# Expert results added in memory by the scatter, and the sums copied to the output

## What was changed

Each batch's sums are stored to an array `sums` in device memory as soon as they are there. The destination number of a row is now its token, and the scatter of a tile adds its results to `sums` instead of storing them. Both experts of a token thus add to the same row, so GpSimd waits, before the first tile of each expert, until all earlier scatters have landed. Result buffers are four instead of two. Idle tiles get 8 blocks of idle rows of their own, whose destinations lie behind the tokens in `sums`; these are filled with zeros at the start. At the end two queues copy half of `sums` each to `out`.

```diff
-    rows_in = nc.dram_tensor("rows_in", (IDLE_ROW + P, ROW), F32, kind="Internal").ap()
-    rows_out = nc.dram_tensor("rows_out", (RESULTS, D), F32, kind="Internal").ap()
+    IDLE = E
+    SLOTS = 4
+    rows_in = nc.dram_tensor("rows_in", (IDLE_ROW + IDLE * P, ROW), F32, kind="Internal").ap()
+    sums = nc.dram_tensor("sums", (TOKENS + (1 + IDLE) * P, D), F32, kind="Internal").ap()
...
+            def store_sums(b):
+
+                sp.wait_ge(x4_s, b + 1)
+                sp.dma_start(sums_v[bass.ds(b, 1)].squeeze(0), x_all[:, bass.ds(b * TT, TT), :]).then_inc(sums_in, 16)
+
-            with sp.Fori(2, B) as b:
+            for b in range(2, 5):
                 load_batch(b)
+            with sp.Fori(5, B) as b:
+                load_batch(b)
+                store_sums(b - 5)
...
-            sp.wait_ge(ey_out[0], 8 * EXPERT_TILES)
-            sp.wait_ge(ey_out[1], 8 * EXPERT_TILES)
-            def load_got(b, k):
-                after(sp, fin_s, b - GOT + 1)
-                sp.dma_start(got[:, k], got_v[bass.ds(b, 1)].squeeze(0)).then_inc(got_in[k], 16)
-
-            for b in range(GOT):
-                load_got(b, b)
-            with sp.Fori(1, B // GOT) as m:
-                for k in range(GOT):
-                    load_got(GOT * m + k, k)
+            for k in range(SLOTS):
+                sp.wait_ge(ey_out[k], 16 + 16 * (EXPERT_TILES // SLOTS))
+            half_out = TOKENS // 2
+            sp.dma_start(out_rows[0:half_out].rearrange("(p n) d -> p (n d)", p=P),
+                         sums[0:half_out].rearrange("(p n) d -> p (n d)", p=P)).then_inc(fin_out, 16)
+            sp.wait_ge(fin_out, 32)
...
+            g.memset(idle_pad, 0.0)
...
-            g.dma_start(rows_in[IDLE_ROW:IDLE_ROW + P, :], pad_rows[:]).then_inc(idle_in, 16)
+            idle_rows = rows_in[IDLE_ROW:IDLE_ROW + IDLE * P, :].rearrange("(a p) d -> p a d", p=P)
+            zero_rows = pad_rows[:, 0:D].rearrange("p (a d) -> p a d", a=1)
+            g.dma_start(idle_rows, idle_pad).then_inc(idle_in, 16)
+            dump = sums[TOKENS:TOKENS + (1 + IDLE) * P, :].rearrange("(a p) d -> p a d", p=P)
+            for k in range(SLOTS):
+                a0, a1 = (1 + IDLE) * k // SLOTS, (1 + IDLE) * (k + 1) // SLOTS
+                g.dma_start(dump[:, a0:a1, :], zero_rows.to_broadcast([P, a1 - a0, D])).then_inc(ey_out[k], 16)
...
-            def store_tile(n, s):
+            def store_tile(n, k, earlier=SLOTS - 1):
+                first = g.value_load(tab_f[0:1, bass.ds(n, 1)], min_val=0, max_val=16)
                 pool.wait_ge(xet_s, n + 1)
-                after(pool, ey_out[s], (n - s) * 8)
+                pool.wait_ge(ey_out[k], 16 + (n - k) * 4)
                 apart(pool)
-                g.tensor_copy(dest_i[:, s:s + 1], dest_all[:, bass.ds(n, 1)]).then_inc(dest_s, 1)
+                g.tensor_copy(dest_i[:, k:k + 1], dest_all[:, bass.ds(n, 1)]).then_inc(dest_s, 1)
                 pool.wait_ge(dest_s, n + 1)
                 pool.wait_ge(ey_s, n + 1)
+
+                for back in range(1, earlier + 1):
+                    pool.wait_ge(ey_out[(k - back) % SLOTS], first + 16 + (n - k) * 4 - (16 if back > k else 0))
                 apart(pool)
-                g.indirect_dma_start(out=rows_out[:],
-                                     out_offset=bass.IndirectOffsetOnAxis(ap=dest_i[:, s:s + 1], axis=0),
-                                     in_=ey[:, s, :], in_offset=None,
-                                     bounds_check=RESULTS - 1, oob_is_err=False).then_inc(ey_out[s], 16)
...
+                g.indirect_dma_start(out=sums[:],
+                                     out_offset=bass.IndirectOffsetOnAxis(ap=dest_i[:, k:k + 1], axis=0),
+                                     in_=ey[:, k, :], in_offset=None, compute_op=ALU.add).then_inc(ey_out[k], 16)
```

More of the change, by code:

```diff
@@ L62, in decoder_layer_kernel @@
     ROW = D + 1
-    RESULTS = B * T * TOP_K
+    TOKENS = B * T
     EXPERT_TILES = TOP_K * NT + E
-    rows_in = nc.dram_tensor("rows_in", (IDLE_ROW + P, ROW), F32, kind="Internal").ap()
-    rows_out = nc.dram_tensor("rows_out", (RESULTS, D), F32, kind="Internal").ap()
+    IDLE = E
+    SLOTS = 4
+    rows_in = nc.dram_tensor("rows_in", (IDLE_ROW + IDLE * P, ROW), F32, kind="Internal").ap()
+    sums = nc.dram_tensor("sums", (TOKENS + (1 + IDLE) * P, D), F32, kind="Internal").ap()
     with ExitStack() as ctx:
@@ L218, in decoder_layer_kernel @@
         p_t = p_full[0:S]
+        idle_pad = p_full[:].rearrange("p h t -> p (h t)")[:, 0:IDLE * ROW].rearrange("p (a d) -> p a d", d=ROW)
         xn_t = old("xn_t", [P, KC, T])
@@ L267, in decoder_layer_kernel @@
         tab_e = sb("tab_e", [1, EXPERT_TILES], I32)
+        tile_f = tile_e
+        tab_f = at[0:1, 0, 0:EXPERT_TILES].bitcast(I32)
         ROUND = 4
@@ L285, in decoder_layer_kernel @@
         dest_all = sb("dest_all", [P, EXPERT_TILES])
[L286 to L293, removed]
+        dest_i = sb("dest_i", [P, SLOTS], I32)
+        eth, eu, eh = (t[:] for t in (th, gate, kg))
+        ey = spare[:, 0:SLOTS * D].rearrange("p (k d) -> p k d", k=SLOTS)
         x_in, ctx_in, w_in, cols_in, exp_w_in = (sem(n) for n in ("x_in", "ctx_in", "w_in", "cols_in", "exp_w_in"))
@@ L323, in decoder_layer_kernel @@
         xe_in = [sem("xe_in0"), sem("xe_in1")]
-        ey_out = [sem("ey_out0"), sem("ey_out1")]
+        ey_out = [sem(f"ey_out{k}") for k in range(SLOTS)]
+        sums_in = sem("sums_in")
         xet_p, xet_s, h_p, eth_s, eu_s, eh_s, eht_p, eht_s, ey_p, ey_s, dest_s = (
@@ L329, in decoder_layer_kernel @@
             sem(n) for n in ("a_p", "b_p", "sth_s", "su_s", "sh_s", "sy_p", "x4_s"))
-        xdest_s, dstep_s, sum1_s, fin_s, fin_out = (
-            sem(n) for n in ("xdest_s", "dstep_s", "sum1_s", "fin_s", "fin_out"))
+        xdest_s, dstep_s, fin_out = (sem(n) for n in ("xdest_s", "dstep_s", "fin_out"))
         raw_in = [sem(f"raw_in{k}") for k in range(4)]
@@ L338, in decoder_layer_kernel @@
         hi_s, lo_s, lo_pool_s, xlo_s, hlo_s = (sem(n) for n in ("hi_s", "lo_s", "lo_pool_s", "xlo_s", "hlo_s"))
-        got_in = [sem(f"got_in{k}") for k in range(GOT)]
         x_v = x.rearrange("b (j p) d -> b p j d", p=P)
-        out_v = out.rearrange("b (j p) d -> b p j d", p=P)
-        got_v = rows_out.rearrange("(b j p k) d -> b p j k d", j=TT, p=P, k=TOP_K)
+        out_rows = out.rearrange("b t d -> (b t) d")
+        sums_v = sums[0:TOKENS, :].rearrange("(b j p) d -> b p j d", j=TT, p=P)
         self_weights = ((wg_sb, w_gate), (wqkv_sb, w_qkv))
@@ L405, in _ @@
             pad_regions(sp, nc.sync, range(0, E // 2))
+            for b in range(B - 5, B - 1):
+                store_sums(b)
             sp.wait_ge(scattered, 16 * B * TT * TOP_K)
@@ L412, in load_tile @@
             def load_tile(n, s):
-                row = nc.sync.value_load(tab_r[0:1, bass.ds(n, 1)], min_val=0, max_val=IDLE_ROW)
+                row = nc.sync.value_load(tab_r[0:1, bass.ds(n, 1)], min_val=0, max_val=IDLE_ROW + (IDLE - 1) * P)
                 after(sp, xet_s, n - 1)
@@ L419, in _ @@
             load_tile(1, 1)
+            store_sums(B - 1)
             with sp.Fori(1, EXPERT_TILES // 2) as m:
@@ L534, in soft_exp @@
                     after(act, o_p, b)
+                    if isinstance(b, int) and b == 0:
+                        act.wait_ge(idle_in, 16)
                 for g in range(0, RG, 2):
@@ L670, in _ @@
             tile_step(EXPERT_TILES - 1, 1, ahead3=False, ahead2=False)
[L673 to L676, removed]
+            for k in range(SLOTS):
+                act.wait_ge(ey_out[k], 16 + 16 * (EXPERT_TILES // SLOTS))
+            half_out = TOKENS // 2
+            act.dma_start(out_rows[half_out:TOKENS].rearrange("(p n) d -> p (n d)", p=P),
+                          sums[half_out:TOKENS].rearrange("(p n) d -> p (n d)", p=P)).then_inc(fin_out, 16)
+            act.wait_ge(fin_out, 32)
         @block.gpsimd
@@ L695, in _ @@
             g.memset(pad_rows[:], 0.0)
-            g.iota(dest[:], [[P * TOP_K, TT], [1, TOP_K]], base=0, channel_multiplier=TOP_K,
+            g.memset(idle_pad, 0.0)
+            g.iota(dest[:], [[P, TT], [0, TOP_K]], base=0, channel_multiplier=1,
                    allow_small_or_imprecise_dtypes=True)
@@ L703, in _ @@
             pool.wait_ge(zeroed, 1)
-            g.iota(pad_rows[:, D:ROW], [[0, 1]], base=RESULTS, channel_multiplier=1,
+            g.iota(pad_rows[:, D:ROW], [[0, 1]], base=TOKENS, channel_multiplier=1,
+                   allow_small_or_imprecise_dtypes=True)
+            g.iota(idle_pad[:, :, D:ROW], [[P, IDLE], [0, 1]], base=TOKENS + P, channel_multiplier=1,
                    allow_small_or_imprecise_dtypes=True)
@@ L772, in mark_rows @@
                 apart(pool)
-                g.tensor_scalar(dest[:], dest[:], float(T * TOP_K), None, ALU.add).then_inc(dstep_s, 1)
+                g.tensor_scalar(dest[:], dest[:], float(T), None, ALU.add).then_inc(dstep_s, 1)
             def scatter(b):
```

(59 more changed lines are left out.)

## The program it belongs to

```python
top_scores, sel = jax.lax.top_k(scores, TOP_K)
sel_flat = sel.reshape(-1)
order = jnp.argsort(sel_flat, stable=True)
top_scores_sorted = top_scores.reshape(-1)[order]
token_idx = order // TOP_K
eid = sel_flat[order]
routed_in = xt[token_idx] * top_scores_sorted[:, None]
...
for e in range(NUM_EXPERTS):
    m = (eid == e)[:, None]
    xe = jnp.where(m, routed_in, 0.0)
    h = jax.nn.silu(xe @ w1[e]) * (xe @ w3[e])
    out_routed = out_routed + jnp.where(m, h @ w2[e], 0.0)
hs = jax.nn.silu(xt @ w1s[0]) * (xt @ w3s[0])
out = hs @ w2s[0]
out = out.at[token_idx].add(out_routed)
...
x = x + _L0_ffn_ref(_layernorm(x, axis=-1), ...)
```

## The kernel as it stood

| | before |
|---|---|
| time, median of 3 (lowest to highest) | 844.0 us (842.0 to 845.88) |
| profiled execution: its time, its span | 843.22 us, 841.4 us |
| busy: PE, DVE, ACT, POOL | 711.1, 560.7, 340.0, 334.3 us |
| DMA: moved; read and written in device memory | 62.46 MB; 39.90 and 23.24 MB |
| expert results to `rows_out` (L854) | 72 scatters, 70.3 us of POOL, 976 ns each |
| loads `w_raw<-rows_out` | 16 of 512 KB, median 6.1 us from issue to landing |
| stores `out<-x_all` | 16 of 256 KB, median 6.3 us |

### Profiler output for the unedited kernel

The page is one execution under the profiler, slowest core; times in us unless marked ns, Lnnn a source line. Parts: engine busy times, 40 slices in busy tenths (PEclk is TensorE's granted clock), DMA queues, the critical chain, the costliest instruction groups (busy, mean ns, idle before and its releaser), DMA issues.

```text
span 841.4 us, 19570 instructions
## 1 busy us (share of the span) xinstructions
PE 711.1 (85%) x5826; PEld 574.5 (68%) x5827; DVE 560.7 (67%) x1450; ACT 340.0 (40%) x784; POOL 334.3 (40%) x483
## 2 busy tenths in 40 slices
PE   4579999999999999999999999766399999999900
PEld 3467677777776777777767767545288888888700
DVE  1465677686775775876867757662677777777646
ACT  2364654544435445344444454230144444444300
POOL 6242345244343453443444433345224444444410
PEclk9898999999999999999999999996699999999955
DMA  8600001011010010110110000334423333333179
GB/s 294 218 20 19 20 26 45 1 44 43 0 43 28 16 43 6 37 43 0 43 37 6 31 1 26 101 113 138 101 75 104 94 97 99 98 100 98 62 249 350
DMA packets 44523, 62.46 MB, mean 74 GB/s; under 512 B 5285, under 2 KB 31663, under 8 KB 44496
## 3 DMA queue, kind: packets, MB, share of 16 engines
q1 hardware_dynamic: 32544, 40.03, 15.4%
q0 software_dynamic: 6576, 16.95, 5.5%
q10 hardware_dynamic: 5376, 5.12, 1.8%
HBM read 39.90 MB, written 23.24 MB: 75 GB/s over the span
## 4 chain that ended last, share of the span: by engine, by line
PE 71%; DVE 11%; issue 6%; DMA 5%; ACT 3%; POOL 2%; DVEq 0%; ACTq 0%; SPq 0%; POOLq 0%
PE bank L1186 12%; PE bank L880 6%; PE quad L1186 6%; PE bank L873 6%; PE quad L889 6%; DVE o_t L1363 6%; PE bank L889 6%; PE quad L1028 4%; PE bank L1052 4%; DMA w_raw<-rows_out 3%; PE bank L953 3%; PE bank L897 3%; PE quad L1008 2%; PE bank L1194 2%; PE bank L907 2%
## 5 line engine op out<-in xcount | busy, mean ns | idle before, releaser
L854 POOL DMA_INDIRECT rows_out<-ek,dest_i x72 | 70.3, 977 | 111.9 <-DVE ek L1611 76.0
L537 ACT ACTIVATE p_full<-quad 120x1024 f32<-120x1024 f32 x64 | 62.0, 1021 | 78.3 <-PE quad L1032 78.3
L782 POOL DMA_INDIRECT rows_in<-xs,pos_cur x64 | 67.1, 1049 | 48.6 <-ACT xs L557 34.0
L1363 DVE RECIPROCAL o_t<-bank 128x512 f32<-128x512 f32 x16 | 53.7, 3357 | 27.7 <-PE bank L1052 27.7
L641 ACT ACTIVATE th<-bank 128x256 f32<-128x256 f32 x72 | 27.6, 383 | 107.5 <-PE bank L1186 107.5
L1348 DVE TENSOR_REDUCE mx<-quad 128x16 f32<-128x1920 f32 x32 | 68.9, 2152 | 2.2 <-PE quad L1008 2.2
L1601 DVE SCALAR_TENSOR_TENSOR gate<-th,bank 128x256 f32<-128x256 f32 x72 | 30.3, 421 | 47.1 <-ACT th L641 47.1
L1186 PE MATMUL bank<-w_hi,xe_hi 128*128 x144 | 58.7, 408 | 0.3 <-issue 0.3
L728 POOL TENSOR_SCALAR var<-mv 128x2 f32<-128x2 f32 x48 | 9.6, 199 | 124.2 <-DVE mv L1261 124.0
L1186 PE MATMUL bank<-w_lo,xe_hi 128*128 x144 | 57.4, 398 | 0.0
L1186 PE MATMUL bank<-w_hi,xe_lo 128*128 x144 | 57.3, 398 | 0.0
(11 more groups left out here) (212 smaller groups left out, 2164.8 us busy)
## 6 DMA issues: line engine op xcount, KB each, us to landing
xe<-rows_in SPq DMA_DIRECT2D x72, 128.5 KB
w_raw<-rows_out SPq DMA_DIRECT2D x16, 512.0 KB, 6.1
x_all<-in_x SPq DMA_DIRECT2D x16, 256.0 KB, 2.7
w_sb<-in_w SPq DMA_DIRECT2D x1, 4096.0 KB, 15.0
w_raw<-in_w SPq DMA_DIRECT2D x2, 2048.0 KB, 9.2
out<-x_all ACTq DMA_DIRECT2D x16, 256.0 KB, 6.3
w_sb<-in_w SPq DMA_DIRECT2D x1, 2048.0 KB, 20.6
ctx_sb<-in_ctx_mem SPq DMA_DIRECT2D x16, 120.0 KB, 2.1
```

The source lines that it names most:

```text
L537: act.activation(p_t[:, h0:h0 + 2 * HR, :], quad[0:S, g:g + 2, :].rearrange("s g (e t) -> s (g e) t", e=HR), ACT.Exp).then_inc(exp_s, 1)
L782: g.indirect_dma_start(out=rows_in[:], out_offset=bass.IndirectOffsetOnAxis(ap=pos_cur[:, j, k:k + 1], axis=0), in_=xs[:, j, k, :], in_off ...
L854: g.indirect_dma_start(out=rows_out[:], out_offset=bass.IndirectOffsetOnAxis(ap=dest_i[:, s:s + 1], axis=0), in_=ey[:, s, :], in_offset=No ...
L1363: dve.reciprocal(o_t[:], half(DD)).then_inc(rec_s, 1)
```

## Timing with the edit

The edit cost 2.0% of the run time.

The kernel became slower: 861.2 us median (858.78 to 862.54) against 843.21 us of the kernel before on the same chip, a ratio of 1.0195 with a 95% interval of 1.0174 to 1.0215. The forecast was 829 us, range 816 to 839.

The account below looks back on a forecast made before the run. Where the change acts, the kernel was taken to be bound by data movement. From 844 us, 16 us for the tail and 2 us for the last scatter came off and 3 us at the start were added: 829 us, range 816 to 839.

Parts of the forecast that it names:

- The expert loop, counted as 0: Expert loop: TensorE busy 80 of 80 us, GpSimd 36, about 2.7 us per tile; adding scatters and waits cost 0.
- The waits: Each expert's first tile: a wait of 2 to 4 us for a landing, nine times, is taken up by four slots.
- a gain of 16 us for the copy: Kernel's end: a 4.2 MB copy taking 21.3 us replaces read-back and additions, so the tail shrinks by about 16 us.
- 2 us for the last scatter: Last scatter: with four result slots it need not wait for the one before last, which gives about 2 us.
- The start, counted as 3 us lost: Kernel's start: five fills instead of one cost 4 to 13 us, GpSimd idle time absorbs about 5, 3 us lost.
- The rival named: End and start: copy at half rate, about 43 us, fills 8 us beyond slack, near 856 us; slower by over 0.5%: 0.06.

## Review

### Why the prediction was wrong

**The main cause.** The kernel became slower because a scatter that adds holds GpSimd 1.56 us where one that stores holds it 0.98 us. That takes GpSimd's step from tile to tile to 2.78 us, above the 2.59 us in which TensorE delivers a tile, so that GpSimd sets the pace of the expert loop and has no slack left to make up the wait at each expert's first tile. From the first scatter to the last the loop took 213.9 us instead of 184.0: 29.9 us lost, more than the 20.2 us that the end gained. With the adds turned back into stores and every wait kept the kernel took 829.05 us instead of 861.2. With the stores kept and only GpSimd's step lengthened by a 0.6 us clearing it took 849.17 us, and its loop 204.7 us, so GpSimd's longer step explains some 20 us of the 29.9. The remaining 9.2 us go with the add's later landing, which lengthens each wait (in the traces 3.65 to 4.19 us from issue to landing ahead of an expert's first tile, against 2.42 to 3.21 us for stores); that part was not tested by itself.

**The expert loop, counted as 0.** The prediction argued that GpSimd is busy only 36 of 80 us and that four slots take up a wait of 2 to 4 us, nine times. This step failed: 29.9 us were lost. 36 us in 31 tiles suggest 1.2 us of work for a tile, but busy time leaves out a gap of 0.87 us in each step, between the cast of the row numbers and the scatter that uses them. The shortest step before was 2.04 us. Against TensorE's 2.59 us for a tile (184.0 us over 71 steps; the prediction took about 2.7) that leaves 0.55 us of slack in a tile; the add took 0.58 us, and the step with stores was itself 0.12 us longer than before. The prediction never priced the add on GpSimd at all. Even after, with GpSimd setting the pace, it shows busy 47 of 80 us. The Trainium skill, DMA: Bandwidth & Descriptors, section SWDGE vs HWDGE vs iDMA, says that software on GpSimd writes the descriptors of its DMAs, and that a DMA that accumulates can be issued only from there. The trace is in line with this: for the same 128 rows GpSimd was held 1.56 against 0.98 us, and the DMA queue shows 144 packets against 48.

**The waits.** Nine were counted and eight happened, as the first tile has none ahead of it. That buffers hide them was right on a condition that did not hold. With stores they cost nothing that shows: 829.05 us with waits, 829.47 without. With adds they cost 15.3 us of the loop: without the waits, but with adds, the loop took 198.6 us and the kernel 844.31 us, the time of the kernel before.

**The end of the kernel.** Right in direction, and too low: a gain of 16 us for the copy and 2 us for the last scatter was forecast, 20.2 us came. The copy of 4.2 MB took 14.9 us from issue to landing. The 21.3 us assumed counted every byte twice against 393 GB/s, and 10.7 us would count it once; the profile, which counts a copied byte once, shows 315 GB/s in the middle of the copy. The 2 us for the last scatter were not there to gain. It was expected to stop waiting for the landing at 800.14 us of an earlier scatter, but GpSimd itself was busy until 801.10 us with the scatter in between, and issued the last one 2.04 us after that one, the shortest step it showed anywhere. With four buffers, stores and no waits the loop took 184.1 us, no less than the 184.0 of before. An add also took 3.7 us to land at the end, where the last store before took 2.1 us.

**The start, counted as 3 us lost.** Right that time would be lost, wrong about the idle time that was to take up part of it: 5.6 us were lost up to the first matmul on an expert's hidden values. GpSimd's five transfers that fill the idle rows and the rows behind the sums took 1.15 + 2.93 = 4.1 us of it, the low end of the 4 to 13 us estimated, but a clearing of 1.80 us stood ahead of them, and the 5 us of idle time on GpSimd that was to absorb them was not slack: the first batch's normalization, on the way to TensorE, waited behind them (variance at 11.52 us instead of 6.67, TensorE's first matmul at 13.43 instead of 8.59). Put into a true gap of GpSimd, the fills let the first matmul on hidden values come 4.6 us earlier (kernel 855.95 us); put a little too early, in front of the first batch's keys, they made it 864.62 us.

**The sum.** 5.6 - 0.1 + 29.9 - 20.2 = 15.2 us, the 15.3 us between the spans. With the loop's loss taken away by stores, the kernel's 829.05 us is the forecast's 829, but partly by chance: its start lost more than the 3 us forecast (first scatter at 623.6 us against 618.2), and its end gained more than the 18 us (17.7 us from the last scatter to the end against 39.2).

**The rival named.** The other side was reached, but not in the way named (a copy at half the rate and fills of 8 us beyond the idle time, 856 us): the copy was faster than assumed, and that 856 us lies near the measured 861.2 us is luck.

### What to carry to other kernels

Read an engine's slack in a loop from its shortest step from one iteration to the next, not from its busy share: the gaps between its own dependent instructions count, and 36 busy of 80 us was nearly full. Buffers hide a recurring wait only if the engine that waits is faster than the one that feeds it; a small lengthening of its step, here of 2.04 us by 0.58 us for the add and 0.12 us beside it, makes both itself and every wait visible. And idle time in front of an instruction is slack only for work whose delay nobody downstream feels: ask which engine waits for the instruction behind the gap where new work is put.

### What the runs showed of the hardware

An indirect scatter of 128 rows of 1 KB that adds in device memory took 1.56 us of GpSimd and a median of 3.8 us from issue to landing; one that stores took 0.98 us, and its landings, where the chains show them, took 2.1 to 3.2 us. A copy of 4.2 MB inside device memory, on two queues with 16 KB for each row of its pattern, took 14.9 us, about 281 GB/s (4.19 MB / 14.9 us).
